# Edge sums: one row of 1500 column numbers in place of three padded rows of 500 as the source of the wide one-hot

**Profile.** The page is one execution under the profiler, slowest core; times in us unless marked ns, Lnnn a source line. Parts: engine busy times, 40 slices in busy tenths (PEclk is TensorE's granted clock), DMA queues, the critical chain, the costliest instruction groups (busy, mean ns, idle before and its releaser), DMA issues. The chain is left out here.

```text
span 6452.9 us, 73383 instructions
## 1 busy us (share of the span) xinstructions
PE 4816.9 (75%) x21195; PEld 3405.8 (53%) x21196; DVE 4347.4 (67%) x7244; ACT 2051.6 (32%) x3707; POOL 1514.2 (23%) x1526
## 2 busy tenths in 40 slices
PE   0110788778888999899797899499757767676989
PEld 0000455434444777787685678388633333335877
DVE  9992999859999333423793550211169999997956
ACT  0000111131111333222342233122247777773332
POOL 3777677507665000011000000300110000000010
PEclk9995999979999999999898999599978888888989
DMA  3330434573345000043330022366444444433300
GB/s 98 132 132 28 115 114 123 120 304 115 107 120 96 5 15 11 25 122 118 130 105 17 10 55 64 143 188 183 145 127 155 153 155 156 155 108 114 123 29 20
DMA packets 376114, 682.89 MB, mean 106 GB/s; under 512 B 90495, under 2 KB 303140, under 8 KB 368234
## 3 DMA queue, kind: packets, MB, share of 16 engines
q1 hardware_dynamic: 300778, 523.52, 24.5%
q0 software_dynamic: 74816, 156.62, 9.3%
q10 hardware_dynamic: 320, 0.40, 0.0%
HBM read 507.64 MB, written 172.62 MB: 105 GB/s over the span
## 5 line engine op out<-in xcount | busy, mean ns | idle before, releaser
L896 PE MATMUL ps<-sum_hot_cell,sum_hot_src 128*128 128x500 bf16 x2640 | 707.0, 376 | 386.0 <-DVE sum_hot_cell L837 198.7
L813 POOL DMA_INDIRECT sum_rows_in<-rel_table,rel_row x880 | 836.2, 950 | 335.5 <-issue 220.6
L837 DVE TENSOR_SCALAR sum_hot_cell<-x_nodes 128x1500 bf16<-128x1500 f16 (+1 forms) x880 | 891.8, 1013 | 0.0
L2120 PE MATMUL ps<-att_ring,acc 125*65 125x500 f32 x1000 | 606.4, 693 | 303.2 <-DVE att_ring L1941 303.0
L2058 ACT ACTIVATE att_ring<-att_ring,att_src 125x625 f32<-125x625 f32 x750 | 555.3, 808 | 257.3 <-DVE att_ring L1916 158.3
L896 PEld LDWEIGHTS ps<-sum_hot_cell,sum_hot_src 128*128 128x128 bf16 x2640 | 257.4, 97 | 664.5 <-issue 473.4
L2128 PE MATMUL ps<-acc,att_ring 125*125 125x257 f32 x2500 | 556.0, 385 | 46.8 <-DVE att_ring L1941 46.8
L902 PE MATMUL ps<-sum_rows_in,sum_hot 128*128 128x256 f32 x1760 | 547.7, 393 | 0.0
L2128 PEld LDWEIGHTS ps<-acc,att_ring 125*125 125x125 f32 x2500 | 474.8, 191 | 125.3 <-DVE att_ring L1941 51.0
L1882 DVE CUSTOM_DVE_ANT_0 att_held<-att_held,aux 125x3125 bf16<-125x3125 bf16 x150 | 510.5, 3409 | 32.3 <-ACT aux L2004 20.9
L1941 DVE SCALAR_TENSOR_TENSOR att_ring<-att_ring,att_held 125x3125 f32<-125x3125 f32 (+1 forms) x162 | 511.9, 3166 | 1.6 <-ACT att_ring L2058 1.3
(11 more groups left out here) (470 smaller groups left out, 8327.5 us busy)
## 6 DMA issues: line engine op xcount, KB each, us to landing
att_held<-cells SPq DMA_DIRECT2D x150, 781.2 KB, 4.5
att_held<-masks SPq DMA_DIRECT2D x150, 762.9 KB
rel_table<-rel_stage SPq DMA_DIRECT2D x50, 2048.0 KB, 6.5
block_w<-in_L_ffn_W SPq DMA_DIRECT2D x64, 1024.0 KB, 7.9
sum_cell<-cells SPq DMA_DIRECT2D x125, 156.2 KB, 4.4
sage_cell<-cells SPq DMA_DIRECT2D x125, 156.2 KB, 2.2
masks<-att_held POOLq DMA_DIRECT2D x24, 762.9 KB, 11.9
sum_rows_in<-rel_table,rel_row POOLq DMA_INDIRECT x880, 2.8
```

The source lines that it names most:

```text
L813: pool.indirect_dma_start(rows_in[:, b, u, :], None, table, bass.IndirectOffsetOnAxis(rows[:, k:k + 1], 0)).then_inc(gathered[b], 16)
L837: dve.tensor_scalar(hot_cell[:, b, u, :], K.columns[:, :, 0:CW], K.cell[:, k], None, ALU.is_equal).then_inc(s_hot, 1)
L896: pe.matmul(K.ps[:, bass.ds(side * 4 + j, 1), 0:BW].rearrange("p a n -> p (a n)"), hot_src[:, b, u, :], hot_cell[:, b, u, j * BW:(j + 1) * ...
L2120: pe.matmul(K.ps[0:W, side, 0:BAND], node_rows[s][0:NPT, h, :], ring[0:NPT, b % RB, v, 0:BAND], start=s == 0, stop=s == NT - 1).then_inc(s ...
```

**Starting point.**

| | before |
|---|---|
| median of three runs | 6453.65 us (6441.43 to 6455.19) |
| profiled execution, its own time | 6454.97 us |
| its span | 6452.9 us |
| VectorE busy, whole span | 4347.4 us (67%) |
| TensorE matmul busy, whole span | 4816.9 us (75%) |
| GpSimd busy, whole span | 1514.2 us (23%) |
| first to last start of L837 | 663.3 to 2063.7 us |
| L837, sum1: 128x1500, 440 times | 431.3 us, 980 ns each |
| L837, sum2: 128x1626, 440 times | 460.6 us, 1047 ns each |

**Computes.**

```python
xs = x[src].reshape(e, nb, -1)
we = w[etype]
msg = jnp.einsum('ebi,ebio->ebo', xs, we)
msg = msg.reshape(e, -1) * norm
agg = jax.ops.segment_sum(msg, dst, num_segments=n)
return agg + bias + x @ loop_w      # done twice, with w1 and then with w2
```

**Patch.** The tile of column numbers becomes one gapless row of 1,500 (sum2: 1,626) numbers. The iota that makes it, the copy to fp16 and the comparison that reads it have one free dimension in place of two. The numbers, the count of instructions, the output tiles and the waits stay as they were.

```diff
-        columns_i = hot[:, :, :, :].rearrange("p b u n -> p (b u n)").bitcast(I32)[:, 0:CROWS * CW].rearrange(
-            "p (r n) -> p r n", r=CROWS)
+        columns_i = hot[:, :, :, :].rearrange("p b u n -> p (b u n)").bitcast(I32)[:, 0:CROWS * CW]
...
-            pool.iota(columns_i, [[CW, CROWS], [1, CW]], base=0, channel_multiplier=0).then_inc(s_columned, 1)
+            pool.iota(columns_i, [[1, CROWS * CW]], base=0, channel_multiplier=0).then_inc(s_columned, 1)
...
-            dve.tensor_copy(K.columns[:, :, 0:CW], columns_i).then_inc(s_columned, 1)
+            dve.tensor_copy(K.columns[:, 0:CROWS * CW], columns_i).then_inc(s_columned, 1)
...
-                    dve.tensor_scalar(hot_cell[:, b, u, :], K.columns[:, :, 0:CW], K.cell[:, k], None,
+                    dve.tensor_scalar(hot_cell[:, b, u, :], K.columns[:, 0:CROWS * CW], K.cell[:, k], None,
                                       ALU.is_equal).then_inc(s_hot, 1)
...
-    K.columns = spare.bitcast(F16)[:, 8200:8200 + CROWS * CPITCH].rearrange("p (r n) -> p r n", r=CROWS)
+    K.columns = spare.bitcast(F16)[:, 8200:8200 + CROWS * CPITCH]
```

**Effect.** Change in run time: +2.4%.

| | before | after |
|---|---|---|
| median | 6452.86 us (8 runs, 6441.43 to 6459.75) | 6607.93 us (8 runs, 6600.43 to 6619.76) |
| ratio to before | | 1.0242, 95% interval 1.0231 to 1.0253 |
| profiled execution, its own time (span) | 6454.97 us (6452.9) | 6608.74 us (6606.7) |
| wide comparison, sum1 / sum2, mean | 980 / 1047 ns | 605 / 642 ns |
| VectorE busy, whole span | 4347.4 us | 4008.9 us |

The change made the kernel slower by 155 us. The operation that it touches became 0.4 us faster, 880 times, and VectorE has 338 us less to do. The time is lost on GpSimd, whose instructions the diff does not touch except for one iota.

The account below looks back on a forecast made before the run. VectorE was taken to bound both edge sums before the change, GpSimd after it. One 0.13 us wait per gather gave 15 us slower, two 125; a little over one, 45 us, gave 6500 us, range 6385 to 6620.

Parts of the forecast that it names:

- VectorE bounds both stages before the change, GpSimd is close behind: Both edge-sum stages: VectorE busy 500 of 500 us, 1.33 and 1.40 us per tile; GpSimd needs 1.25 us per gather.
- The wide comparison falls to 500 to 590 ns: VectorE, both edge sums: from 980 and 1047 ns to 500 to 590 ns in one row, about 0.95 us per tile.
- A faster VectorE would be worth 100 us with the gathers undisturbed: Both edge sums: GpSimd sets the pace at 1.25 us per tile, saving 440 x 0.08 + 440 x 0.15 = 100 us.
- The gathers will be held up: GpSimd, edge sums: VectorE work delays gathers; break-even delay 0.08 us per gather in sum1, 0.15 in sum2; slower 0.57.
- The size of the wait per gather: Edge sums: each gather meets a little over one wait of the scatter's mean size, about 0.13 us; kernel 45 us slower.
- the case of two waits of 0.13 us: Edge sums: each gather waits twice at about 0.13 us, making the kernel 125 us slower; no chance of its own.
- The way to the other side: Edge sums: gathers wait only 0.05 us, GpSimd runs at 1.30 us per tile, kernel near 6395 us; faster 0.31.

**Why the prediction was right in direction and wrong in size.**

**The main cause.** With its column numbers in one row the wide comparison, the largest of VectorE's three operations per tile, runs in a faster form that holds up GpSimd's gather of table rows: a gather that starts while such a comparison runs is held until the comparison ends, and often by the next one too. The mean gather went from 950 to 1216 ns. There are 880 of them, and with VectorE faster it is the gather that sets the pace. The 450 that started in a running comparison were held 0.50 us each on average; they make up 225 of the 235 us that were lost in gathers.

Three runs isolate this. With two padded rows of column numbers for three, gaps kept, the kernel took 6610 us, as after the change, so the gaps do not matter. With comparisons as short as after the change (609 ns, over 780 columns) but still from three padded rows it took 6381 us and the mean gather 954 ns, so the new rhythm does not matter. With one gapless row in f32, where a comparison is as slow as before the change (994 ns), it took 6978 us and the mean gather 1642 ns, so the higher speed is not what disturbs. What is left is the form of the operation, and how long one lasts.

That the thing held is a port is seen in no trace. The Trainium skill, SBUF — State Buffer, "Who interferes with whom", says that VectorE in a two-port mode and GpSimd contend for a shared pair of ports, that whoever issues first has it for the whole instruction, and that the other is blocked fully. The traces agree that a gather which comes second waits to the comparison's end. They do not agree that a gather which comes first has the pair for its whole length: in the kernel after, 63 undelayed gathers have a whole wide comparison inside them, started at most 0.22 us after the gather, and these comparisons took no longer than others (at most 645 ns).

**VectorE bounds both stages before the change, GpSimd is close behind: right.** VectorE was busy 500 of 500 us in both, at 1.33 and 1.40 us per tile; the undisturbed gather needs 1.25.

**The wide comparison falls to 500 to 590 ns: nearly.** It fell to 605 ns for 1500 columns and 642 for 1626, which was enough to take VectorE off the path.

**A faster VectorE would be worth 100 us with the gathers undisturbed: too much.** It is 68 us, measured with the shortened padded comparison. The forecast multiplied the difference in pace by 440 tiles per stage. But the gathers run up to five groups ahead, so that before the change their own stages spanned only 569 and 600 us, not 440 x 1.33 = 585 and 440 x 1.40 = 616. The time from the last gather to the last matmul of a stage did not shrink with it: 22 and 24 us before, 21 and 23 with the shortened comparison.

**The gathers will be held up: right, and by enough to make the kernel slower.** The forecast took this from the scatter of edge records, an indirect DMA of GpSimd's in an earlier stage, which rises from 956 ns to a median of 1037 (mean 1097) under two-input VectorE operations, and from the rare 599 ns of the narrow one-hot by destination.

**The size of the wait per gather, "a little over one" of 0.13 us: this is the step that failed.** By the forecast's own sum its 45 us stand for a mean wait of 0.17 us; measured are 1216 - 950 = 0.27 us, twice the 0.13 it started from. The scatter's waits came from another kind of VectorE operation and were no measure for these. Nor does each gather wait about once: half of them wait hardly at all and half 0.50 us each, as a gather held by one comparison mostly meets the next one too. In the f32 run one gather lasted 2.36 us across two comparisons. The forecast had named the case of two waits of 0.13 us, with 125 us, as possible and put its likeliest case near one.

**The sum with measured terms.** With the shortened padded comparison, where gathers are not held, those of the two stages spanned 553.5 + 551.9 = 1105 us; after the change 662.5 + 673.5 = 1336. The difference of 231 us is the 0.262 us between the mean gathers of the two runs (954 and 1216 ns), 880 times. Undisturbed gathers would have been 64 us shorter than before the change, so the stages grew by 231 - 64 = 167 us. About 13 us come back, most of them behind the last gather of each stage, which leaves the 154 us between the two profiled executions. The forecast was 45 us slower; 155 were measured by the medians. The time stayed inside the stated range of 6385 to 6620 us only because the range was wide: the change is more than three times the one forecast.

**The way to the other side, a brief wait of 0.05 us and a faster kernel at 6395 us:** not what happened; even the best execution with halved comparisons, at 0.08 us per gather, took 6456 us.

**What to carry to other kernels.**

Before making a VectorE operation faster, find which engine is next in the stage and whether the faster form can hold that engine up: here 0.4 us gained per tile on VectorE cost 0.27 us per gather on GpSimd, which was within 6% of being the bound in the first stage. Read a wait's price from the operation that will cause it: the scatter's mean wait behind other VectorE operations, 0.14 us, was half of what the gathers met.

Column numbers in three rows, against a flat output, kept the comparison at its slower speed (980 ns for 1500 columns) and the gathers at 950 ns. It was not the padding: two padded rows behaved as one gapless row. No other count of rows was run. Where the faster form is wanted beside indirect DMAs, shorter instructions may lose less: with each comparison cut in two the loss was 60 us in place of 155, in four executions that differed by 84 us.

**What the runs showed of the hardware that was not expected.**

- The gather can be held up more than once: 2.36 us for one of 0.95 (1.41 us extra) with no VectorE operation over 1.3 us. The delay falls at two places of the gather: when a comparison runs at its start, and near its end, where it finishes about 0.12 us after the comparison.
- Between these two places it is not held: a wide comparison of 0.60 us ran wholly inside a gather of 0.95 us, and neither was longer for it.
- The holding goes both ways: the wide comparison, 591 ns at its shortest, took up to 830 ns in the kernel after. All but one of the 21 that took over 0.70 us started 0.52 to 0.69 us into a gather.
- Cutting each comparison in two made the executions of one kernel differ by 84 us, and in the traced one the two engines ran for long stretches at one period of 1.25 us, in which hardly a gather waited.
